# A transformer chain with a hypernetwork adapter: other strips of rows, and two weight loads moved

## The diff under test

The strips are formed from eight neighbouring rows instead of every fourth row, so that the moving columns of the strip product lie contiguous in groups of eight; the addition to the static weights reads the product in the matching order. The factor 0.1 moves from VectorE's addition to ScalarE's copy. The addition for the second matrix is done in two whole instructions instead of four halves. The loads of `gate_w` and `hidden_w` are issued behind the query, key, value and output weights, into another region and on a semaphore each.

```diff
--- before.py
+++ after.py
@@ -191,7 +191,7 @@
         actT = spare[:, 4096:8192].rearrange("p (b m l) -> p b m l", b=B, m=M)
         x2b = spare[:, 2048:3072].rearrange("p (b t d) -> p b t d", b=B, t=NT)
         junk = spare[:, 3584:4096]
-        gate_hidden = spare[:, 4096:5120].rearrange("p (s m d) -> p s m d", s=2, m=M)
+        gate_hidden = hyper[:, 0, 1024:2048].rearrange("p (s m d) -> p s m d", s=2, m=M)
         up_nat = spare[:, 5120:6144].rearrange("p (s m d) -> p s m d", s=2, m=M)
         squared = spare[:, 3072:3584].rearrange("p (t d) -> p t d", d=D)
         h_s, q_s = probs[:, 0], probs[:, 1]
@@ -199,7 +199,7 @@
         x2, x3, x4 = x_tok, xb, x1
 
 
-        names = """constants_set ld_cond ld_x0 ld_x1 ld_ws0 ld_ws1 ld_l0 ld_qkvo ld_bd ld_bu ld_gh ld_out ld_up ld_down qk_lo m_evac ln_y0 ln_y1 ln_scaled
+        names = """constants_set ld_cond ld_x0 ld_x1 ld_ws0 ld_ws1 ld_l0 ld_qkvo ld_bd ld_bu ld_gh0 ld_gh1 ld_out ld_up ld_down qk_lo m_evac ln_y0 ln_y1 ln_scaled
             ld_rows ident_set ident_ready  ones_ready identb_ready v_ones vst_zero wide_zero w_sq_done
             rows_ready tanh_in tanh_done shift_steps shift_ready 
             down_steps down_q_ready s_maxed m_hi m_split ring_filled ring_done q_first k_first pv_done v_staged
@@ -315,6 +315,9 @@
             sp.dma_start(x_tok[:, 1], x_d[1]).then_inc(S["ld_x1"], 16)
             for n, w in enumerate((Wq, Wk, Wv, Wo)):
                 sp.dma_start(qkvo[:, n, :], w).then_inc(S["ld_qkvo"], 16)
+            sp.wait_ge(S["hyper_turned"], PIECES)
+            for n, w in enumerate((gate_w, hidden_w)):
+                sp.dma_start(gate_hidden[:, n], w.rearrange("(p m) d -> p m d", m=M)).then_inc(S[f"ld_gh{n}"], 16)
             sp.dma_start(out_nat[:, :], out_w).then_inc(S["ld_out"], 16)
             sp.dma_start(down_nat[:, :], down_w).then_inc(S["ld_down"], 16)
             for n, v in enumerate((out_b, ln_w, ln_b, lin_b)):
@@ -322,8 +325,6 @@
                              ).then_inc(S["ld_rows"], 16)
 
             sp.wait_ge(S["hyper_mm"], 2 * PIECES)
-            for n, w in enumerate((gate_w, hidden_w)):
-                sp.dma_start(gate_hidden[:, n], w.rearrange("(p m) d -> p m d", m=M)).then_inc(S["ld_gh"], 16)
             for s in range(2):
                 sp.dma_start(up_nat[:, s], up_w[s * FF:(s + 1) * FF, :].rearrange("(p m) d -> p m d", m=M)
                              ).then_inc(S["ld_up"], 16)
@@ -551,7 +552,7 @@
             def hyper_product(w, k):
                 pe.wait_ge(S["hyper_turned"], PIECES * w + k + 1)
                 pe.wait_ge(S["block_ready"], PB)
-                turned = hyperT[:, w, QP * k:QP * (k + 1), :].rearrange("p q (x j) -> p j q x", j=4)
+                turned = hyperT[:, w, QP * k:QP * (k + 1), :].rearrange("p q (j x) -> p j q x", j=4)
                 at, end = L // 2 * (k % 2), L // 2 * (k % 2 + 1)
                 for j in range(4):
                     last = pe.matmul(hyper_bank(w, k)[C * j:C * (j + 1), at:end], cond_block[:, :],
@@ -584,7 +585,7 @@
                               ).then_inc(S["down_mm"], 1)
 
             def l0_up(b, half):
-                pe.wait_ge(S["wb_ready"], 3 * B)
+                pe.wait_ge(S["wb_ready"], 2 * B)
                 pe.wait_ge(S["down_relu"], 2 * b + half + 1)
                 if b == 1 and half == 1:
                     pe.wait_ge(S["first_weight_out"], 1)
@@ -601,7 +602,7 @@
                 last.then_inc(S["qkvo_tr"], 1)
 
             def first_weight():
-                pe.wait_ge(S["ld_gh"], 32)
+                pe.wait_ge(S["ld_gh0"], 16)
                 pe.wait_ge(S["cols_ready"], 1)
                 for m in range(M):
                     last = pe.transpose(bank[7][:, m * P:(m + 1) * P], gate_hidden[:, 0, m, :], ident[:, :])
@@ -641,7 +642,7 @@
                 ring_free(pe, ("weights", f))
                 to = ring_bank(("weights", f))
                 if f in (0, 1):
-                    pe.wait_ge(S["ld_gh"], 32)
+                    pe.wait_ge(S[f"ld_gh{f}"], 16)
                     src = [gate_hidden[:, f, m, :] for m in range(M)]
                 elif f == 2:
                     pe.wait_ge(S["ld_out"], 16)
@@ -1098,7 +1099,7 @@
                 at, end = QP * (ks[0] % 2), QP * (ks[-1] % 2 + 1)
                 src = hyper_bank(w, ks[0]).rearrange("p (q x) -> p x q", q=2 * QP)[:, :, at:end]
                 half = 2 * QP * (ks[0] // 2)
-                act.activation(hyper_rows[w][:, :, half + at:half + end], src, ACT.Copy).then_inc(S["hyper_out"], 1)
+                act.activation(hyper_rows[w][:, :, half + at:half + end], src, ACT.Copy, scale=DELTA_SCALE).then_inc(S["hyper_out"], 1)
 
             def first_weight_out():
                 act.wait_ge(S["first_weight_tr"], 1)
@@ -1443,19 +1444,15 @@
                                       ).then_inc(S["cols_ready"], 1)
 
 
-            def delta(w, halves):
+            def delta(w):
                 dve.wait_ge(S["l0_sum"], 1)
-                n = C // halves
-                for half in range(halves):
-                    dve.wait_ge(S["hyper_tr"], 2 * w + (half + 1 if halves == 2 else 2))
-                    product = S_BUF[w][:, :].rearrange("p (r z) -> p z r", z=C)[:, 0:PB * B, n * half:n * (half + 1)].rearrange(
-                        "p (a b) r -> p b a r", b=B)
-                    for b in range(B):
-                        dve.scalar_tensor_tensor(
-                            wbT[:, w, b, :].rearrange("p (a r) -> p a r", a=PB)[:, :, n * half:n * (half + 1)],
-                            product[:, b], DELTA_SCALE,
-                            l0_T[:, w, :].rearrange("p (a r) -> p a r", a=PB)[:, :, n * half:n * (half + 1)], ALU.mult, ALU.add
-                            ).then_inc(S["wb_ready"], 1)
+                dve.wait_ge(S["hyper_tr"], 2 * w + 2)
+                product = S_BUF[w][:, :].rearrange("p (x j z) -> p z j x", j=4, z=C)[:, 0:PB * B].rearrange(
+                    "p (a b) j x -> p b a j x", b=B)
+                for b in range(B):
+                    dve.tensor_tensor(wbT[:, w, b, :].rearrange("p (a j x) -> p a j x", a=PB, j=4), product[:, b],
+                                      l0_T[:, w, :].rearrange("p (a j x) -> p a j x", a=PB, j=4), ALU.add
+                                      ).then_inc(S["wb_ready"], 1)
 
             for k in range(PIECES):
                 turn(0, k)
@@ -1465,9 +1462,9 @@
             turn(1, 2)
             turn(1, 3)
             l0_weights()
-            delta(0, 1)
+            delta(0)
             x_plus_bias(0)
-            delta(1, 2)
+            delta(1)
             x_plus_bias(1)
 
             def first_block(b, ts):
```

## What the kernel has to compute

```python
# h_lang (2, 32); Wdd, Wdu (128*128, 32); bdd, bdu (128*128,); Wd, Wu (128, 128)
dWd = ((h_lang @ Wdd.T + bdd) * 0.1).reshape(B, 128, 128)
dWu = ((h_lang @ Wdu.T + bdu) * 0.1).reshape(B, 128, 128)
Wd_b = Wd + dWd
Wu_b = Wu + dWu
down = relu(einsum('bld,bnd->bln', x, Wd_b) + bd)
up = einsum('bln,bdn->bld', down, Wu_b) + bu
x = x + up
...
silu(x @ gate_w.T) * (x @ hidden_w.T) @ out_w.T + out_b
```

## The kernel as it stood

| what | before |
|---|---|
| time, median of 3 runs | 193.46 us (193.0 to 193.93) |
| time of the profiled execution | 192.93 us |
| span of the profiled execution | 191.1 us |
| TensorE busy | 175.2 us (92%) |
| VectorE busy | 146.0 us (76%) |
| ScalarE busy | 135.8 us (71%) |
| GpSimd busy | 57.3 us (30%) |
| mean granted TensorE clock | 0.987 of full speed |

### Its profile

One profiled execution on the slowest core, in us unless ns is written; L12 is line 12 of the kernel. 1 busy time (PEld: TensorE's weight loads), 2 busy tenths in 40 slices (PEclk: granted clock), 3 DMA queues, 4 the chain that ended last, 5 costly groups with the idle time before them and its releaser, 6 DMA issues.

```text
span 191.1 us, 3593 instructions
## 1 busy us (share of the span) xinstructions
PE 175.2 (92%) x1169; PEld 87.0 (46%) x1169; DVE 146.0 (76%) x278; ACT 135.8 (71%) x304; POOL 57.3 (30%) x154
## 2 busy tenths in 40 slices
PE   5699979998999999999999999999999999999840
PEld 5143746454433344343343434445445847645420
DVE  2785747997677999898999989579856632699984
ACT  3032575999789778888889889777566448588890
POOL 8998400086310110111121011622002050013661
PEclk9999999999999999999999999999999999999995
DMA  5999715895999000000000000000000000000002
GB/s 167 360 391 339 217 53 183 260 242 126 298 268 223 0 7 2 4 3 2 5 2 2 5 2 1 8 2 0 2 3 0 0 0 3 0 0 0 2 5 110
DMA packets 7821, 15.74 MB, mean 82 GB/s; under 512 B 1210, under 2 KB 3194, under 8 KB 7546
## 3 DMA queue, kind: packets, MB, share of 16 engines
q1 hardware_dynamic: 7536, 15.37, 26.9%
q0 software_dynamic: 256, 0.13, 0.3%
q10 hardware_dynamic: 10, 0.00, 0.0%
HBM read 10.68 MB, written 4.72 MB: 81 GB/s over the span
## 4 chain that ended last, share of the span: by engine, by line
PE 75%; DVE 9%; DMA 6%; ACT 5%; issue 2%; POOL 2%; SPq 0%; DVEq 0%; POOLq 0%; ACTq 0%
PE bank L790 18%; PE bank L763 15%; PE bank L751 7%; PE bank L1023 7%; PE bank L872 5%; DVE maxes L1526 4%; DMA small_w<-in_L_cond_ffn_beta_w 3%; PE bank L557 3%; PE bank L997 3%; DMA spare<-in_L_cond_hidden_w 3%; PE bank L675 1%; PE bank L653 1%; PE bank L775 1%; DVE spare L1571 1%; PE bank L689 1%
## 5 line engine op out<-in xcount | busy, mean ns | idle before, releaser
L1526 DVE TENSOR_REDUCE maxes<-bank 128x2 f32<-128x1024 f32 x64 | 77.0, 1223 | 9.4 <-PE bank L751 9.1
L1305 ACT ACTIVATE probs<-bank 128x512 f32<-128x512 f32 x128 | 68.7, 599 | 13.6 <-PE bank L763 10.2
L763 PE MATMUL bank<-Qst,Kst 64*128 64x512 f32 x128 | 44.1, 464 | 0.1
L751 PE MATMUL bank<-Kst,Qst 64*128 64x512 f32 x128 | 39.9, 450 | 0.5 <-DVE maxes L1526 0.3
L790 PE MATMUL bank<-probs,Vst 128*32 128x256 f32 (+1 forms) x408 | 38.1, 445 | 0.0
L763 PEld LDWEIGHTS bank<-Qst,Kst 64*128 64x128 f32 x128 | 19.3, 183 | 25.2 <-ACT probs L1305 16.2
L751 PEld LDWEIGHTS bank<-Kst,Qst 64*128 64x128 f32 x128 | 16.1, 184 | 5.7 <-DVE maxes L1526 4.6
L426 POOL CAST max_split<-maxes 128x8 fp32r<-128x8 f32 x12 | 2.3, 192 | 49.2 <-DVE maxes L1526 49.2
L790 PEld LDWEIGHTS bank<-probs,Vst 128*32 128x32 f32 x408 | 8.0, 108 | 15.6 <-ACT probs L1305 8.4
L872 PE MATMUL bank<-hT,gate_hiddenT 128*128 128x512 f32 x32 | 14.9, 599 | 0.0
L1023 PE MATMUL bank<-up_T,hT 128*128 128x512 f32 x32 | 14.9, 599 | 0.0
(11 more groups left out here) (214 smaller groups left out, 273.6 us busy)
## 6 DMA issues: line engine op xcount, KB each, us to landing
hyper<-in_L_cond_Wdd SPq DMA_DIRECT2D x4, 512.0 KB, 5.9
hyper<-in_L_cond_Wdu SPq DMA_DIRECT2D x4, 512.0 KB, 9.4
kept_rows<-Qst SPq DMA_DIRECT2D x8, 256.0 KB, 3.8
kept_rows<-hyper SPq DMA_DIRECT2D x8, 256.0 KB, 4.0
Qst<-kept_rows SPq DMA_DIRECT2D x2, 512.0 KB, 6.9
Kst<-kept_rows SPq DMA_DIRECT2D x2, 512.0 KB, 8.2
Qst<-kept_rows SPq DMA_DIRECT2D x2, 320.0 KB, 4.4
Kst<-kept_rows SPq DMA_DIRECT2D x2, 320.0 KB, 6.1
```

What stands on the lines that cost most here:

```text
L751: mm = pe.matmul(S_BUF[n % 2][:, i * L:(i + 1) * L], Qst[at:at + SEP, pair, t * P:(t + 1) * P], Kst[at:at + SEP, pair, :], start=True, sto ...
L763: pe.matmul(ring_bank(key), Kst[at:at + SEP, pair, c * P:(c + 1) * P], Qst[at:at + SEP, pair, :], start=True, stop=True).then_inc(S["ring_ ...
L1305: act.activation(probs[:, c % 2, j, :], ring_bank(("e", g, c, j)), ACT.Exp, scale=ATTN_SCALE).then_inc(S["ring_done"], 1)
L1526: dve.tensor_reduce(maxes[:, pair % 2, :, t], S_BUF[n % 2][:, :].rearrange("p (q k) -> p q k", k=L), AX_X, ALU.max).then_inc(S["s_maxed"], 1)
```

## Forecast, written ahead of the run

The prediction took TensorE to bound the kernel from 9.7 to 20.9 us, where the change acts. Its terms, 1.75 + 0.5 = 2.25 us, taken from 193.46 gave 191.2 us, range 190.2 to 192.8.

## Timing with the edit

Run time went down by 0.83%.

| what | before | changed |
|---|---|---|
| time, median | 193.55 us (4 executions, 193.0 to 193.93) | 191.84 us (4 executions, 191.38 to 192.36) |
| ratio to before | 1 | 0.9917, 95% interval 0.9888 to 0.9946 |
| time of the profiled execution | 192.93 us | 191.38 us |
| span | 191.1 us | 189.6 us |
| TensorE / VectorE / ScalarE busy | 175.2 / 146.0 / 135.8 us | 174.7 / 145.5 / 135.8 us |

In these executions the change made the kernel 1.7 us faster (0.8%). Run again later, twelve executions of the same changed kernel ranged from 190.99 to 195.85 us with a median of 193.93 us, beside 192.28 to 194.39 us and a median of 193.38 us in 23 of the kernel before: taken together, these twelve had no gain.

What follows compares the result with a forecast made beforehand.

Steps and rivals of the forecast that it cites:

- the earlier gate loads: Removes L607's 0.72 us wait for the hidden weights; about 0.5 us counts, since normalised rows were complete only at 25.94 us.
- the additions and the factor: VectorE's additions end before the relu the next product needs, and ScalarE's factor costs nothing: 0.
- the forecast path: From the strip products to the features; scores and maxima start from these and shift with them, 2.25 us earlier.
- 0.45 us less per group: Strip products at L557: contiguous columns halve the column time of about 0.9 us per group of eight.
- The term of 1.75 us: Strip products behind 9.7 us: of 2.7 us TensorE work in six groups, 1.75 us comes through at the turning back.
- The 18.1: Start in us of the turning back (L567), instead of 19.84, after ScalarE's last copy ends near 18.05.
- VectorE's last turning ends at 16.56 us whatever TensorE does: Floor ahead of the turning back: 13.97 + 2.59 us; a product (0.6 us) and three copies of 0.39 us follow.
- The counter-argument: Strongest rival: TensorE loses its clock before 20 us, remaining 6 us run at half speed, about 195 us; slower given 0.04.

## Looking back

### Why the prediction was right in its direction, and where it missed

The prediction was 191.2 us, from 190.2 to 192.8, with 2.25 us of gain: 1.75 us from strip products that read contiguous columns, 0.5 us from the earlier gate loads, nothing from the additions and the factor. Measured were 191.84 us and a gain of 1.7 us, ratio 0.9917 (0.9888 to 0.9946).

That the time fell into the range was in part luck. The four executions behind it had spans of 189.0 to 189.7 us; of twelve later ones of the same kernel only three had such spans, and the median of all twelve was 193.93 us, outside the range and 0.55 us above the kernel before beside it. And in the trace the forecast path, up to the features from which the attention starts, gave 1.15 us of the 2.25; 0.35 us more came at the very end of the kernel, in rows that the prediction did not mention.

**The main cause: contiguous columns in the strip products.** A group of eight strip instructions went from 1.09 to 0.64 us wherever TensorE ran at full speed. With only the stride of four floats put back into the changed kernel, the time was 193.34 us, ratio 0.9992 to the kernel before (0.9971 to 1.0014), and none of twelve spans was below 190.5 us. The prediction took the price from another product with contiguous columns (403 ns against 629; a median over products of 256 and of 512 columns) and expected 0.45 us less per group. That size was right, though its working was loose: two groups in 1.99 us are 1.0 us each and not 0.9, and the saving is 44% of that and not half. The Trainium skill ("SBUF — State Buffer", Door 1: The DMA port swizzle) says that SBUF has lines of 16 bytes and that reading from a new line at every access costs bandwidth; the stride was 16 bytes, and the 616 to 636 ns of before against 379 to 404 agree. No run here tried another stride.

**The term of 1.75 us, for the shorter strip products, was mis-sized: 0.69 us in the trace.** It rested on TensorE running at full speed behind 9.7 us. In the changed kernel it ran at half speed until about 14.5 us, where a contiguous group takes 1.08 us, as long as a strided one. So only four of the six groups behind 9.7 us saved 0.45 us each (1.81 us together, from the fifth group's start to the turning back, which are TensorE's last transposes of the products), and against it stood a fifth group that began 1.12 us later: 0.38 us by a later landing, the other 0.74 us by small products and transposes at half speed (four transposes 1.03 us instead of 0.61). With TensorE kept busy by spare products (eight instead of six ahead of the first group, and four behind the second), every group took 0.64 us, the turning back started at 18.09 us where 18.1 had been forecast, the features came 2.21 us earlier where 2.25 had been forecast, and the kernel took 190.38 us, 3.1 us less than before. The span of the traced execution was 2.6 us shorter, 2.21 by the features and the rest mostly at the end; why the times differ by 3.1 us is not shown. The same spare products were not tried in the kernel before, where the small products of that stretch ran at full speed already (0.49 us a pair, 0.61 us for four transposes). The 18.1 was in part luck as well. By the prediction's own terms, 16.56 us for the last turning, 0.6 for a product and three copies of 0.39, it would be 18.3; it comes out near 18.0 only if the first copy runs beside the product. So it did here, but what released that copy at 17.05 us were the transposes of the static weights, which had waited until 16.36 us for a load that the prediction did not have in its chain.

**"VectorE's last turning ends at 16.56 us whatever TensorE does" was wrong.** It was the floor that the prediction set under the gain. VectorE copies the conditioned columns between two turnings, and that copy waits for TensorE (the product of L538, L539 in the changed kernel, for which the copy there idled 0.80 us). When TensorE came late, the last turning ended at 15.01 + 2.36 = 17.37 us. It cost nothing beside the first miss, since TensorE's rows from 14.8 us to the turning back follow each other without a gap. An engine's work is a floor only if nothing in its own list ahead of it waits on the engine whose speed is in question.

**The gate loads: 0.5 us in the trace, none in the time.** With this part alone the features came 0.47 us earlier in the profiled execution, but twelve executions had a ratio of 0.9999 (0.9977 to 1.0022), and their median span was 191.15 us against 191.2. The additions and the factor were forecast at 0. The kernel that kept them and the gate loads without the contiguous columns had 0.9992 in its time, but a median span of 190.7 us against 191.3, and the 0.35 us at the end of the kernel appear only in traces of kernels with the factor and the whole additions: so 0 was too low by a few tenths in the spans, by what way is open.

**The counter-argument named the right danger, though not its course.** It was that the less busy TensorE loses its clock before 20 us and the time comes to about 195 us. In the traces of the changed kernel TensorE had not yet reached full speed when the strips began; only with eight spare products first did it reach it and fall back, behind an idle stretch of 1.81 us. In nine of twelve further executions the changed kernel took 193.47 to 195.85 us; in the trace of a neighbouring kernel (gate loads put back) that took 196.02 us, TensorE was at half speed until about 21 us. The first four executions, on which the ratio rests, had none of these. So the gain of 0.8% holds for executions in which full speed comes by about 14.5 us, as in both traces of the changed kernel, and not for all.

What stays open: why full speed comes at 14.5 us in some executions and at 21 in another, why it came earlier with strided columns (by 7.4 us in two traces, by 11.8 us in a third), and what the executions of 193.5 to 194.5 us do, of which there is no trace. Ahead of the first group TensorE idled 1.03 us both in the trace with the earlier gate loads alone, which was at full speed by 7.3 us, and in the second trace of the changed kernel, which was not, so the length of that stretch alone does not decide it. Of the untraced executions the record has the mean granted clock: four of the twelve, with spans of 192.0 to 192.2 us, had 0.959 or 0.960, the others 0.985 to 0.989. A stretch at half speed lowers the mean by half of its share of the span, so a difference of 0.027 would be some 10 us more at the lower level (an estimate from 192 us and these means); where they lie is not known. Nor was it followed why the row at the end comes 0.35 us sooner.

### What to carry to other kernels

Price a strided moving operand (the one streamed through TensorE) by a contiguous product of the same shape in the same trace, and then ask at what clock the faster one will run: a strided product whose length does not follow the clock (1.11 and 1.09 us at half and at full speed) hides it, and the contiguous one (1.08 and 0.64 us) does not. When a change takes work from TensorE near the start of a kernel, compare the same small instruction (a transpose, a spare product) in both traces before trusting the granted clock there. Time such a change in many executions, in more than one session: here the first four all showed the gain, and of the next twelve only three. Then look for idle stretches in which TensorE falls back: four more spare products in a stretch of 1.8 us, with two more ahead, narrowed the changed kernel's range of 190.99 to 195.85 us to 190.01 to 190.45 us in six executions.

### What was not expected of the hardware

- A strided strip group of eight instructions took 1.11 us at TensorE's half speed and 1.09 us at full speed; a contiguous one 1.08 and 0.64 us.
- The granted clock in the records read 1.00 in stretches where the spare products' instructions took 421 ns each and transposes 417 ns, as against 275 and 272 ns elsewhere; in the kernel with eight spare products the column read 0.50 in a stretch with the same long groups.
- An idle stretch of 1.81 us ahead of the small transposes was followed by half speed until about 14.5 us; with the stretch cut to 0.87 us by four spare products (8.18 to 9.34 us), full speed stayed.
